# A transformer layer with a mixture of experts: which row the empty lanes of an expert tile's gather read

**Profiler page.** The page is one execution under the profiler, slowest core; times in us unless marked ns, Lnnn a source line. Parts: engine busy times, 40 slices in busy tenths (PEclk is TensorE's granted clock), DMA queues, the critical chain, the costliest instruction groups (busy, mean ns, idle before and its releaser), DMA issues.

```text
span 369.2 us, 7381 instructions
## 1 busy us (share of the span) xinstructions
PE 351.4 (95%) x2483; PEld 256.6 (70%) x2484; DVE 232.2 (63%) x677; ACT 141.7 (38%) x446; POOL 175.0 (47%) x161
## 2 busy tenths in 40 slices
PE   8999999999999999999986998699999999899996
PEld 3554454544545888888865997699788888578774
DVE  2476568976784865556773667546676455576652
ACT  0610200123043234331153775377677676133331
POOL 1037255957574033333336775235777710677700
PEclk9999999999999999999999999899999999999999
DMA  3965000000006999260003699865777782234410
GB/s 116 295 208 227 1 2 0 2 2 0 2 2 182 287 287 358 74 241 17 28 14 72 149 178 149 168 146 158 206 219 228 188 174 88 74 118 123 128 44 28
DMA packets 28243, 46.03 MB, mean 125 GB/s; under 512 B 6864, under 2 KB 22736, under 8 KB 27312
## 3 DMA queue, kind: packets, MB, share of 16 engines
q1 hardware_dynamic: 22912, 32.65, 27.4%
q0 software_dynamic: 4656, 12.72, 17.2%
q10 hardware_dynamic: 640, 0.20, 0.3%
HBM read 34.93 MB, written 10.62 MB: 123 GB/s over the span
## 4 chain that ended last, share of the span: by engine, by line
PE 83%; DMA 8%; DVE 5%; issue 2%; ACT 1%; POOL 1%; SPq 0%; ACTq 0%; DVEq 0%
PE ps L1274 16%; PE ps L1371 16%; PE ps L1461 8%; PE ps L1502 7%; PE ps L1467 7%; DMA expert_out<-arena 5%; PE ps L1615 4%; PE ps L1307 4%; PE ps L1653 4%; PE ps L1437 4%; PE ps L1353 2%; PE ps L1331 2%; PE ps L1635 2%; PE ps L1625 1%; DMA arena<-normed_tokens,src_i 1%
## 5 line engine op out<-in xcount | busy, mean ns | idle before, releaser
L572 POOL DMA_INDIRECT arena<-normed_tokens,src_i x63 | 61.3, 973 | 40.4 <-PE ps L1437 18.0
L1274 PE MATMUL ps<-xT,arena 128*128 128x512 f32 x160 | 71.2, 597 | 0.2
L536 POOL TENSOR_TENSOR arena<-arena 128x1024 f32<-128x1024 f32 x20 | 47.1, 2357 | 43.6 <-DVEq L859 43.6
L1371 PE MATMUL ps<-arena 128*128 128x256 f32 x256 | 61.9, 387 | 0.0
L1274 PEld LDWEIGHTS ps<-xT,arena 128*128 128x128 f32 x160 | 29.6, 190 | 35.3 <-issue 34.4
L1371 PEld LDWEIGHTS ps<-arena 128*128 128x128 f32 x256 | 46.2, 190 | 5.7 <-issue 0.2
L951 DVE SCALAR_TENSOR_TENSOR arena<-arena,ps 128x128 f32<-128x128 f32 x71 | 20.4, 287 | 46.3 <-ACT arena L681 46.2
L552 POOL TENSOR_SCALAR ring<-iota,rank_k,cst 128x128 f16<-128x128 f16 x28 | 21.8, 793 | 53.8 <-DVE rank_k L937 53.8
L673 ACT ACTIVATE arena<-ps,ln_sb 128x128 f32<-128x128 f32 x142 | 44.1, 367 | 7.0 <-PE ps L1437 6.6
L559 POOL DMA_INDIRECT arena<-expert_out,slot_i x32 | 30.8, 962 | 27.3 <-DMA expert_out<-arena 17.9
L1467 PE MATMUL ps<-arena 128*128 128x128 f32 x256 | 35.1, 281 | 5.2 <-ACT arena L673 5.2
(11 more groups left out here) (182 smaller groups left out, 525.9 us busy)
## 6 DMA issues: line engine op xcount, KB each, us to landing
expert_out<-arena SPq DMA_DIRECT2D x63, 128.0 KB, 2.9
arena<-wed SPq DMA_DIRECT2D x2, 2048.0 KB, 10.5
arena<-wq SPq DMA_DIRECT2D x2, 1024.0 KB, 10.0
arena<-wo SPq DMA_DIRECT2D x1, 2048.0 KB, 8.0
arena<-weg SPq DMA_DIRECT2D x1, 2048.0 KB, 11.2
arena<-weu SPq DMA_DIRECT2D x1, 2048.0 KB, 17.4
arena<-weg SPq DMA_DIRECT2D x1, 1536.0 KB, 10.7
arena<-weu SPq DMA_DIRECT2D x1, 1536.0 KB, 14.3
```

The source lines that it names most:

```text
L536: nc.gpsimd.tensor_tensor(dst, a, b, ALU.add).then_inc(rope_done, 1)
L572: pool.indirect_dma_start(out=xg[:, n % XG, :], out_offset=None, in_=xd, in_offset=bass.IndirectOffsetOnAxis(ap=src_i[:, n // E, n % E:n % ...
L1274: last = nc.tensor.matmul(slot(job)[:, e, :], w, xT[:, hc, c * CW:(c + 1) * CW], start=(hc == 0), stop=(hc == HC - 1))
L1371: last = nc.tensor.matmul(ps[:, B_WO[t % 2], 0:H], oT[:, h, i * P:(i + 1) * P], wo_sb[:, h, :], start=(h == 0), stop=(h == HQ - 1))
```

**Old kernel.**

| | before |
|---|---|
| median of 3 runs | 368.24 us (368.01 to 370.12) |
| the profiled execution's own time | 371.33 us |
| its span | 369.2 us |
| TensorE busy | 351.4 us (95%) |
| VectorE, ScalarE, GpSimd busy | 232.2, 141.7, 175.0 us |
| gathers of token rows (L572) | 63, on GpSimd 0.97 us each |
| mean DMA rate | 125 GB/s |
| mean granted TensorE clock | 0.995 |

**Reference program.**

```python
probs = softmax(xf @ gate_w.T)                     # 1024 tokens x 32 experts
_, sel = top_k(probs + bias_e, 4)                  # 4 experts for each token
rw = take_along_axis(probs, sel); rw = rw / sum(rw)
cw[t, sel] = rw                                    # 0 for all other experts
g = einsum('th,ehi->tei', xf, weg); u = einsum('th,ehi->tei', xf, weu)
moe_y = einsum('tei,eih->th', silu(g) * u * cw[:, :, None], wed)
```

**Patch.** The row numbers are no longer copied from PSUM: VectorE takes the maximum of each with its lane's number (`cst[:, C_PART]` holds p in partition p). A lane with a token keeps its row, as that is at least p; an empty lane p reads row p where it read row 0. It applies to both lists, that of the expert tiles and that of the over tiles.

```diff
+            def to_rows(part):
+
+                nc.vector.tensor_scalar(src_i[:, part], ps[:, B_SRC, 0:E], cst[:, C_PART:C_PART + 1], None,
+                                        ALU.max).then_inc(sources_ready, 1)
+
             def over_sources():
                 dve.wait_ge(over_filled, 1)
-                nc.vector.tensor_copy(src_i[:, 1], ps[:, B_SRC, 0:E]).then_inc(sources_ready, 1)
+                to_rows(1)
...
             dve.wait_ge(sources_filled, NT)
-            nc.vector.tensor_copy(src_i[:, 0], ps[:, B_SRC, 0:E]).then_inc(sources_ready, 1)
+            to_rows(0)
             add_up(NT - 1)
```

**Forecast.** The prediction took TensorE to pace the tile loop at 1.545 us a tile, except in one DMA jam: 368.2 - 6.8 = 361.4 us, plus 0.6 us kept back, gave 362.0 us, range 359.5 to 367.0.

**Outcome.** Run time went down by 1.3%.

| | before | after |
|---|---|---|
| median of 4 runs | 368.12 us (367.19 to 370.12) | 364.38 us (363.89 to 364.98) |
| the profiled execution's own time | 371.33 us | 364.11 us |
| its span | 369.2 us | 362.1 us |
| TensorE busy | 351.4 us (95%) | 349.7 us (97%) |
| the indirect gathers' queue, share of 16 engines | 17.2% | 13.0% |

The ratio is 0.9865 with an interval of 0.983 to 0.9901: the change makes the kernel faster. The 364.11 us is one of the four runs of its median, the 371.33 us is not.

What follows compares the result with a forecast made beforehand.

Steps and rivals of the forecast that it cites:

- Reads of one row queue up, and cost more than reads of different rows.: Gathers: 3968 of 8064 lanes hold no token and all read one row; such reads were assumed to queue up.
- The jam between expert tiles 9 and 21 costs 6.8 us and goes.: Tile loop: tiles 9 to 21 take 25.31 us where 18.54 would do; the 6.8 us lost should go.
- Gather packets come near 0.178 us, and stores land near 2.8 us again.: DMA in the jam: gather packets fall from 0.378 to near 0.178 us, store landing from 8.0 to near 2.8 us.
- The emptiest tiles make the jam.: Expert tiles: the tiles of the jam were assumed to be the emptiest; no row showed it outright.
- The rest moves forward with the tiles.: After the jam: the remaining work, paced by TensorE, moves forward with the 6.8 us gained.
- The maximum costs what the copy cost.: VectorE's row numbers: the maximum replaces a copy of the same shape, and no other work moves.
- 368.2 - 6.8 = 361.4 us, with a small rest 362.0 us.: Whole kernel: the sum, with 0.6 us kept back for a small rest of the jam, as fillers share 128 rows.
- that one repeated row is the cheap read: Rival, gathers: 128 different rows lengthen packets, a jam twice as long gives 375.0 us; slower had chance 0.04.
- that stores and loads jam by themselves: Weaker rival, DMA: the jam comes from stores and loads together and nothing moves; within 1% had chance 0.23.

**Why the prediction was right in its mechanism and short in its base.**

The main cause: when the empty lanes of an expert tile all read one row, the gather's packets take more than twice as long, and the DMA engines that the stores need too are full. From 216 to 236 us the gathers' queue held 68% of their time and the stores' queue 27%, with the change 34% and 34%. With 128, 8 or 2 different filler rows a gather packet took 0.156 to 0.170 us between 216 and 236 us; with one row, be it row 0 or row 1, 0.378 to 0.404 us. The times go with it, each as a ratio to the kernel before: 0.9865 for the change, 0.9867 with eight rows, 0.9886 with two, but 0.9992 with row 1 alone, where the maximum is in the kernel too, and 1.0633 (394.9 us) when all lanes, those with tokens too, read row 0.

- *Reads of one row queue up, and cost more than reads of different rows.* The cost is shown, by the run that changed only which single row is read (no gain) and by the run that gave all lanes one row (23 us slower). Where and how the reads wait for each other, no row shows.
- *The jam between expert tiles 9 and 21 costs 6.8 us and goes.* It goes: 25.31 us became 18.81 us, and the wait of ScalarE for stores, 6.3 us, is gone. It was worth 6.5 us: twelve times the tile pace (7.73 / 5, which is 1.546 us and not 1.545) leaves out a further matmul after tile 9, by which tile 10 starts 1.8 us after it in both kernels. And it is the picture of one execution: in a second profile of the kernel before, of 371.31 us, this stretch lost 0.9 us and all expert tiles from tile 9 on 2.6 us; much of the rest was lost in the first tiles.
- *Gather packets come near 0.178 us, and stores land near 2.8 us again.* The packets did, with 0.166 us. The profile of the changed kernel has no landing times for these stores; it shows only that ScalarE no longer waits for them.
- *The emptiest tiles make the jam.* In part. The reference, with its default inputs, gives expert tiles 10 to 21 289 tokens for 1536 lanes (19%) and the ten tiles ahead of them 520 for 1280 (41%). But the last four expert tiles are emptier still (17 tokens for 512 lanes), and the last six over tiles are wholly empty; in the first profile of the kernel before the chain has no wait for a DMA at either. With the change made for the over tiles alone a packet took 0.161 us from 290 to 302 us, when the last over tiles are gathered, where it had taken 0.331 us; yet the kernel took 371.9 us, 1.0017 of before, and the jam stayed, with 0.404 us a packet. So empty lanes slow the packets in both kinds of tiles, and in these profiles cost time only among the expert tiles.
- *The rest moves forward with the tiles.* Right: the first over tile starts 7.2 us earlier, the span is 7.1 us shorter.
- *The maximum costs what the copy cost.* Nearly: 244 ns instead of 183 ns, once for each list.
- *368.2 - 6.8 = 361.4 us, with a small rest 362.0 us.* This is the step that missed, by 2.4 us. The 6.8 us were read from an execution that took 371.33 us, and were taken off the median of others, 368.2 us. From the execution's own time, 371.33 - 6.8 = 364.5 us; measured were 364.38 us. The term was too large for the runs that it was subtracted from: by the medians they had 368.12 - 364.38 = 3.7 us to lose, and the forecast took 6.2 us. That 364.5 us comes so close is partly luck: the jam gave 6.5 us, and 0.9 us at the start was not in the sum. The base was low, too: it was the median of three runs, and in the later sets the same kernel took 371.8 and 371.7 us, of which eight filler rows gained 6.2 us.
- *Not in the sum:* the first gathers. In the first profile the tiles behind them started 0.9 us later than with the change. In the second profile of the kernel before TensorE's granted clock fell to 0.50 after the wait for the first gather, tiles 0 and 1 took 2.08 us each for matmuls that take 1.16 us there with the change and 0.89 us later, and its third tile started 2.9 us later (206.54 us) than with eight filler rows (203.61 us).
- *Rivals:* that one repeated row is the cheap read fell, as packets were shorter with 128, 8 and 2 rows and longest with one row for all lanes (0.500 us); that stores and loads jam by themselves fell with the run that gave all lanes one row, where stores and loads were the same.

The kernel before is not the same from one set of runs to another: 367.2 to 370.1 us beside the changed kernel (363.9 to 365.0 us), and 370.1 to 373.4 us beside eight filler rows (364.6 to 368.2 us). What stays open: no trace was taken of an execution of the kernel before near 368 us, so which part of the loss was smaller there is not known.

The stores run on the same engines as the gathers: in the kernel before, where the gathers filled 68% of the 16 engines the stores landed after 8.0 us, and where they filled 42% after 2.8 us. The Trainium skill, page "DMA: Bandwidth & Descriptors", section "Queues, rings and completion order", says that each engine takes turns between the queue rows that have work, a packet at a time; by that rule a store waits the longer, the longer the gather packets beside it take, and the trace agrees: 8.0 us beside packets of 0.378 us, 2.8 us beside packets of 0.178 us.

Why two rows may suffice can be estimated. With all lanes on one row, from 197 to 216 us the gathers moved 1.48 MB in 19 us, 78 GB/s, with 90% of the engines' time in their packets, and from 216 to 236 us, beside the stores, 1.31 MB in 20 us, 65 GB/s, with 75%. At 100% both would come to 86 or 87 GB/s. The tiles want 128 KB every 1.545 us, 85 GB/s. So gathers of one row would need nearly all of the engines' time at the tile pace and leave none for the stores, while two rows need 42 GB/s each. This is an estimate from those rows, and it takes the time of a packet as given by the row alone; what in the memory sets it was not tried. The Trainium skill, the same page, section "Latency and other measured facts", reports DMA copies between HBM tensors that run at half rate when the rows lie at a pitch of 4 or 8 MiB, and offers streams that meet in one memory channel as an inference; no run here tells whether one row is slow for that reason.

**What to carry to other kernels.**

Padding lanes of a gather should not all point at one row: where nothing reads their results, give them different rows by one small instruction. Here a maximum does it, because the token in lane p has a number of at least p. Two rows removed the slow packets; eight took 1.6 us less than two, most of it at the start of the tiles. A direct transfer that lands late can be the victim of another queue: compare the time that a packet of each queue takes in a good and in a bad stretch. And take a loss read from a profile off that profiled execution's own time, not off the median of other runs.

**What the runs showed of the hardware that was not expected.**

The cost of repeated reads is not in proportion to the repeats: 0.39 us a packet with one filler row, 0.170 us with two, 0.156 us with eight. And a first gather that lands 0.75 us later (3.62 us in the second profile of the kernel before, 2.87 us with eight filler rows) went with a third tile that started 2.9 us later: 0.7 us by the later first tile, the rest by matmuls at a lower granted clock, 0.50 from 203 to 207 us against 1.00 with eight filler rows. The wait does not bring the clock down each time: in the first profile of the kernel before TensorE sat idle for 1.48 us ahead of its first gathered tile and the clock stayed at 1.00, in the second for 1.46 us and it fell. What decides it stays open.
